# Routing batches of eight pairs, and an extra key in place of the maximum under the attention denominators

### Which function is being tuned?

```python
h = L0_tok(x)                                    # 128 images, 169 tokens each, 128 wide
h = h + attn(layernorm(h))
h = h + ffn(layernorm(h))
# attention, per image
score  = (sigmoid(x @ Wq) @ sigmoid(x @ Wv).T) / sqrt(128)
masked = where(triu(ones(s, s)), -inf, score)    # a query sees only earlier keys
rest   = softmax(masked[:, 1:, :])
attn   = concatenate([zeros(first row), rest])   # token 0 attends to nothing
out    = attn @ sigmoid(x @ Wk)
# experts, per token
probs  = softmax(x @ Ws + bs)                    # 8 experts
routes = argmax(probs)
out    = expert[routes](x) * max(probs)
```

### What does the change do?

Ten batches of four pairs (pairs 0 to 39) become five of eight; the later batches stay. For a batch of eight, the second half of the choice, the ranks and the place each come one step later than for a smaller one. The payload ring grows from 16 to 24 pairs; other buffers shrink or share storage, the ring of incoming token rows and that of expert weights from four to three. In the scores' bank one more row, a key with score -46 in scaled terms and a value of zero, is filled once; the products read 118 keys rather than 117, so a denominator is never zero, and the maximum with 1e-30 goes.

```diff
-BATCH = 4
-BATCHES = [(4 * b, 4) for b in range(14)] + [(56, 3), (59, 2), (61, 2), (63, 1)]
+BATCH = 8
+BATCHES = [(8 * b, 8) for b in range(5)] + [(40 + 4 * b, 4) for b in range(4)] + [(56, 3), (59, 2), (61, 2), (63, 1)]
...
+NO_KEY = -46.0 * 4.0 * float(np.sqrt(np.float32(D)))
...
-        RING = 4 * BATCH
-        HINS = 4
+        RING = 3 * BATCH
+        HINS = 3
+        KEYS = HEAD + 1
...
-        q1 = sb("tanh_q_plus_one", [128, 2, PAIR])
+        q1 = tqk[:, :, 0, :]
...
-        ex = sb("exp_logits", [128, BATCH, 3, EXPERTS])
+        ex = lb
...
-        INIT_V, INIT_SCORES, INITS = 1, 3, 14 + RING
+        INIT_V, INIT_SCORES, INITS = 1, 6, 17 + RING
...
-        W_FIRST, W_EVERY = 6, 5
+        W_FIRST, W_EVERY = 8, 5
...
+        def large(b):
+            return b is not None and pairs_of(b) > 4
+
+        def chosen_at(n):
+
+            b = batch_ending(n - 3)
+            if large(b):
+                return b
+            b = batch_ending(n - 2)
+            return None if large(b) else b
+
+        def placed_at(n):
+
+            b = batch_ending(n - 4)
+            if large(b):
+                return b
+            b = batch_ending(n - 3)
+            return None if large(b) else b
...
-                nc.vector.memset(s_ps[:, 0:E_COLS], MASKED).then_inc(s_init, 1)
+                for at, n, value in ((E_T, E_A, MASKED), (E_A, TOKENS, NO_KEY), (E_Z, TAIL, MASKED), (E_BT, TOKENS, NO_KEY)):
+                    nc.vector.memset(s_ps[:, at:at + n], value).then_inc(s_init, 1)
...
-                    nc.vector.tensor_scalar(den[:, 0, :], o[:, :, D], 1e-30, None, ALU.max).then_inc(s_den, 1)
-                    dve.wait_ge(s_den, 2 * p + 1)
-                    nc.vector.reciprocal(den[:, 1, :], den[:, 0, :]).then_inc(s_den, 1)
-                    dve.wait_ge(s_den, 2 * p + 2)
+                    nc.vector.reciprocal(den[:, :], o[:, :, D]).then_inc(s_den, 1)
+                    dve.wait_ge(s_den, p + 1)
...
-                    if (b := batch_ending(n - 3)) is not None:
+                    if (b := placed_at(n)) is not None:
                         place(b)
                     if (b := batch_ending(n - 2)) is not None:
                         choose_a(b)
+                    if (b := chosen_at(n)) is not None:
                         choose_b(b)
...
-                        nc.tensor.matmul(o_ps[0:HEAD, k * (D + 1):(k + 1) * (D + 1)], es[0:HEAD, at:at + HEAD],
-                                         vs[0:HEAD, k, :], start=True, stop=True)
+                        nc.tensor.matmul(o_ps[0:HEAD, k * (D + 1):(k + 1) * (D + 1)], es[0:KEYS, at:at + HEAD],
+                                         vs[0:KEYS, k, :], start=True, stop=True)
```

More of the change, by code:

```diff
@@ L687, in attention @@
         hin = sb("h_in", [128, HINS, 3, D])
-        den = sb("denominators", [128, 2, 3])
+        den = sb("denominators", [128, 3])
         pay = sb("payload", [128, RING, 3, PAY])
@@ L699, in attention @@
         oh = sb("one_hot", [128, TILES + 1, EXPERTS], BF16)
-        ex = sb("exp_logits", [128, BATCH, 3, EXPERTS])
+        ex = lb
         se = sb("sum_exp", [128, 2, BATCH, 3])
-        rr, rro, pos = (sb("ranks", [128, TILES, EXPERTS]), sb("own_rank", [128, TILES, EXPERTS]),
-                        sb("position", [128, TILES]))
+        rr, pos = sb("ranks", [128, TILES, EXPERTS]), sb("position", [128, TILES])
+        rro = rr
         idx = sb("row_index", [128, 4, TILES], I32)
-        w_ffn = sb("w_ffn_f32", [128, 4, EXPERTS * D])
-        b2 = w_ffn[0:96, 1:4, :]
-        b2_mid = sb("b2_middle", [96, EXPERTS * D], BF16)
+        W_RING = 3
+        w_ffn = sb("w_ffn_f32", [128, W_RING, EXPERTS * D])
+        b2 = w_ffn[0:96, 0:3, :]
+        b2_mid = w_ffn[0:96, 0, 0:EXPERTS * D // 2].bitcast(BF16)
         qk_ps = kept.psum[:, 0:2, 0:PAIR]
@@ L724, in attention @@
         s_cs, s_ws0 = sem("w_s_means"), sem("w_s_centred")
-        s_w = [sem(f"w_part_loaded{i}") for i in range(4)]
+        s_w = [sem(f"w_part_loaded{i}") for i in range(W_RING)]
         s_sc = [sem(f"scattered{i}") for i in range(4)]
-        INIT_V, INIT_SCORES, INITS = 1, 3, 14 + RING
+        INIT_V, INIT_SCORES, INITS = 1, 6, 17 + RING
         CHOICE, PLACE = 6, 5
@@ L758, in w_part @@
             names, c = ("w2_hi", "w2_lo") if i >= FC else ("w1_hi", "w1_lo"), i % FC
-            return w_ffn[:, i % 4, :], ffn[names[0]][c][:, :], ffn[names[1]][c][:, :], i
+            return w_ffn[:, i % W_RING, :], ffn[names[0]][c][:, :], ffn[names[1]][c][:, :], i
         with nc.Block() as block:
@@ L775, in load_w @@
                 def load_w(i):
-                    if 1 <= i < 4:
+                    if i < W_RING:
                         sp.wait_ge(s_b2_step, 7)
-                    if i >= 4:
-                        sp.wait_ge(s_w_lo, i - 3)
+                    else:
+                        sp.wait_ge(s_w_lo, i - W_RING + 1)
                     src, c = a["w2" if i >= FC else "w1"], i % FC
-                    sp.dma_start(w_ffn[:, i % 4, :], src[:, c * EXPERTS * D:(c + 1) * EXPERTS * D])\
-                        .then_inc(s_w[i % 4], 16)
+                    sp.dma_start(w_ffn[:, i % W_RING, :], src[:, c * EXPERTS * D:(c + 1) * EXPERTS * D])\
+                        .then_inc(s_w[i % W_RING], 16)
                 for p in range(PAIRS):
@@ L787, in _ @@
                         sp.dma_start(b2[:, 0, :], a["b2"].broadcast_to([96, EXPERTS * D])).then_inc(s_b2, 16)
-                        load_w(0)
                     if p == 8:
-                        for i in range(1, 4):
+                        for i in range(W_RING):
                             load_w(i)
-                    i, at = divmod(p - W_FIRST - 6, W_EVERY)
-                    if at == 0 and 0 <= i < 4:
-                        load_w(i + 4)
+                    i, at = divmod(p - W_FIRST - 5, W_EVERY)
+                    if at == 0 and 0 <= i < 2 * FC - W_RING:
+                        load_w(i + W_RING)
                 plan.sync(sp)
@@ L867, in _ @@
                         whole, hi, lo, i = part
-                        act.wait_ge(s_w[i % 4], 16 * (i // 4 + 1))
+                        act.wait_ge(s_w[i % W_RING], 16 * (i // W_RING + 1))
                         nc.scalar.activation(hi, whole, ACT.Copy, scale=W_SCALE).then_inc(s_w_hi, 1)
@@ L880, in more_inits @@
                     nc.vector.memset(v1[:, :, :, D:D + 1], 2.0).then_inc(s_init, 1)
-                    nc.vector.memset(o_ps[96:128, 0:3 * (D + 1)], 0.0).then_inc(s_init, 1)
+                    nc.vector.memset(o_ps[96:128, 0:3 * (D + 1)], 1.0).then_inc(s_init, 1)
                     nc.vector.memset(t_ps[:, 0:3 * D], 0.0).then_inc(s_init, 1)
@@ L912, in split_b2 @@
                         dve.wait_ge(s_b2_step, 3)
-                        nc.vector.tensor_copy(b2_mid[:, :], rest).then_inc(s_b2_step, 1)
+                        nc.vector.tensor_copy(b2_mid, rest).then_inc(s_b2_step, 1)
                     if n == 5:
                         dve.wait_ge(s_b2_step, 4)
-                        nc.vector.tensor_tensor(rest2, rest, b2_mid[:, :], ALU.subtract).then_inc(s_b2_step, 1)
+                        nc.vector.tensor_tensor(rest2, rest, b2_mid, ALU.subtract).then_inc(s_b2_step, 1)
                         dve.wait_ge(s_b2_step, 5)
@@ L931, in add_attended @@
                     dve.wait_ge(s_ops, p + 1)
-                    nc.vector.tensor_scalar(den[:, 0, :], o[:, :, D], 1e-30, None, ALU.max).then_inc(s_den, 1)
-                    dve.wait_ge(s_den, 2 * p + 1)
-                    nc.vector.reciprocal(den[:, 1, :], den[:, 0, :]).then_inc(s_den, 1)
-                    dve.wait_ge(s_den, 2 * p + 2)
+                    nc.vector.reciprocal(den[:, :], o[:, :, D]).then_inc(s_den, 1)
+                    dve.wait_ge(s_den, p + 1)
                     dve.wait_ge(s_hin[p % HINS], 48 * (p // HINS + 1))
-                    b = batch_of(p)
-                    if b >= 4:
-                        dve.wait_ge(s_sc[b % 4], scattered(b - 4))
+                    if p >= RING:
+                        b = batch_of(p - RING)
+                        dve.wait_ge(s_sc[b % 4], scattered(b))
                     for k in range(3):
@@ L942, in add_attended @@
                             out=pay[0:N[k], p % RING, k, 0:D], in0=o[0:N[k], k, 0:D],
-                            scalar=den[0:N[k], 1, k:k + 1], in1=hin[0:N[k], p % HINS, k, :],
+                            scalar=den[0:N[k], k:k + 1], in1=hin[0:N[k], p % HINS, k, :],
                             op0=ALU.mult, op1=ALU.add)
@@ L1000, in choose_a @@
                     lg = lg_ps[:, 0:n * TR].rearrange("p (j k x) -> p j k x", j=n, k=3)
+                    if b >= 1:
+                        dve.wait_ge(s_place, PLACE * (b - 1) + 1)
                     nc.vector.tensor_tensor(lb[:, 0:n, :, :], lg, rs, ALU.mult).then_inc(s_lb, 1)
@@ L1143, in attend @@
                     for k, at in enumerate((E_A, E_B)):
```

(8 more changed lines are left out.)

### Where does the old version spend its time?

The page is one execution under the profiler, slowest core; times in us unless marked ns, Lnnn a source line. Parts: engine busy times, 40 slices in busy tenths (PEclk is TensorE's granted clock), DMA queues, the critical chain, the costliest instruction groups (busy, mean ns, idle before and its releaser), DMA issues. The chain is left out here.

```text
span 914.1 us, 27036 instructions
## 1 busy us (share of the span) xinstructions
PE 816.5 (89%) x7876; PEld 751.3 (82%) x7889; DVE 727.9 (80%) x2874; ACT 600.5 (66%) x1378; POOL 581.3 (64%) x670
## 2 busy tenths in 40 slices
PE   3569999999699999999999999249999999999994
PEld 2569999999488888989889999238999999999983
DVE  5779999999678777777777778737888888888872
ACT  2658999999544444444444444038899898989982
POOL 3429999999204655666656557705666666687764
PEclk9779999999799999999999999669999999999997
DMA  9957988984414333322222222322332323233320
GB/s 357 426 204 271 327 305 286 332 292 172 146 32 127 98 87 93 89 77 68 68 73 74 70 70 59 98 56 64 86 88 83 90 76 86 76 90 85 90 71 5
DMA packets 74800, 122.20 MB, mean 134 GB/s; under 512 B 14845, under 2 KB 63359, under 8 KB 72026
## 3 DMA queue, kind: packets, MB, share of 16 engines
q1 hardware_dynamic: 60058, 98.06, 32.3%
q0 software_dynamic: 14080, 22.55, 8.2%
q10 hardware_dynamic: 576, 0.54, 0.2%
HBM read 85.77 MB, written 36.29 MB: 134 GB/s over the span
## 5 line engine op out<-in xcount | busy, mean ns | idle before, releaser
L807 POOL DMA_INDIRECT rows_by_expert<-attn_payload,attn_row_index x192 | 194.5, 1013 | 162.6 <-DVE attn_row_index L1060 108.4
L1406 POOL DMA_INDIRECT out<-ffn_out_rows,ffn_rows x184 | 201.6, 1096 | 108.0 <-DVE ffn_x_n L1467 64.9
L618 PE MATMUL bank<-tok_scaled_weights,tok_x_row 128*128 128x128 f32 x1216 | 144.8, 276 | 4.0 <-DVE tok_scaled_weights L539 3.5
L618 PEld LDWEIGHTS bank<-tok_scaled_weights,tok_x_row 128*128 128x128 f32 x1216 | 140.6, 192 | 7.4 <-DVE tok_scaled_weights L539 6.1
L1435 ACT ACTIVATE ffn_gelu<-bank,b_sb 128x256 f32<-128x256 f32 x368 | 143.8, 481 | 2.6 <-PE bank L1536 2.6
L406 POOL TENSOR_SCALAR tok_scaled_weights<-tok_w,tok_gamma 128x128 f32<-128x128 f32 x169 | 116.7, 700 | 23.1 <-PE bank L603 19.3
L1552 PE MATMUL bank<-w_hi,ffn_gelu_hi 128*128 x736 | 131.1, 219 | 0.0
L1484 DVE TENSOR_TENSOR ffn_gelu_lo<-ffn_gelu,ffn_gelu_hi 128x1024 f16<-128x1024 f32 x92 | 112.7, 1225 | 22.7 <-ACT ffn_gelu_hi L1446 20.6
L1554 PE MATMUL bank<-w_hi,ffn_gelu_lo 128*128 x736 | 130.3, 219 | 0.0
L1553 PE MATMUL bank<-w_lo,ffn_gelu_hi 128*128 x736 | 130.2, 219 | 0.0
L336 ACT ACTIVATE tok_scaled_weights<-tok_w,tok_gamma 128x128 f32<-128x128 f32 x355 | 115.6, 388 | 19.1 <-PE bank L603 8.9
(11 more groups left out here) (206 smaller groups left out, 1976.1 us busy)
## 6 DMA issues: line engine op xcount, KB each, us to landing
tok_x_row<-x_tiles SPq DMA_DIRECT2D x13, 3328.0 KB, 12.3
ffn_rows<-rows_by_expert SPq DMA_DIRECT2D x92, 132.0 KB, 2.2
hnT<-x_img SPq DMA_DIRECT2D x8, 1352.0 KB, 22.2
h_rows<-tok_h_row SPq DMA_DIRECT2D x13, 832.0 KB, 13.1
attn_h_in<-h_rows SPq DMA_DIRECT2D x64, 117.0 KB
attn_w_ffn_f<-w SPq DMA_DIRECT2D x8, 512.0 KB, 3.9
attn_h_in<-h_rows SPq DMA_DIRECT2D x128, 26.0 KB
rows_by_expert<-attn_payload,attn_row_index POOLq DMA_INDIRECT x192
```

Source lines behind the costliest of these rows:

```text
L618: last = nc.tensor.matmul(o, tile(t, k), wg[:, t % 4, k, :], start=False, stop=k == TILES_IN - 1 and i == n - 1)
L807: nc.gpsimd.indirect_dma_start(out=kept.by_expert[:, :], out_offset=bass.IndirectOffsetOnAxis(ap=idx[0:n, b % 4, 3 * j + k:3 * j + k + 1], ...
L1406: nc.gpsimd.indirect_dma_start(out=out[:, :], out_offset=bass.IndirectOffsetOnAxis(ap=pay[:, j % SLOT_UNROLL, k, D + 3:D + 4].bitcast(I32) ...
```

### What were the times without the change?

| what | us |
|---|---|
| median of three runs (915.11 to 915.66) | 915.21 |
| the profiled execution's own time | 916.01 |
| its span in the profile | 914.1 |
| PE (TensorE matmul) busy in the span | 816.5 |
| DVE (VectorE) busy | 727.9 |
| ACT (ScalarE) busy | 600.5 |
| POOL (GpSimd) busy | 581.3 |

### What happened to the run time?

New time over old: 1.0024, so close to no change.

The kernel after the change takes 917.84 us, the median of 11 runs (916.87 to 919.13), beside 915.48 us (914.41 to 916.61, 11 runs) for the kernel before on the same chip. The ratio is 1.0024, with a 95% interval of 1.0016 to 1.0032: slower by about 2.4 us. The profiled executions took 917.17 us (span 915.2) and 916.01 us (span 914.1).

A forecast was written before the change was run, and what follows sets the result against it. The prediction took TensorE to bound the attention stage. With 0.6 us added at the start, 0.2 at the end and about a microsecond in between given back, and the ranks near nothing, it forecast 914.7 us, range 912.4 to 916.6.

The forecast's parts named there:

- In the attention stage TensorE is the limit: Attention stage: TensorE is busy 38.94 and 40.00 of 40 us in two windows, while VectorE has nine to ten free.
- TensorE's waits: Attention stage: the setup wait grows by 0.6 us; small waits later shrink by a microsecond or two as VectorE gets freer.
- VectorE's steps: End of the attention stage: they lie on the path, and the last pair's missing maximum gives back some 0.2 us.
- The maximum: Under the attention denominators: 157 ns per pair on VectorE, 64 give back 10.0 us, beside TensorE's work.
- The danger named: Batches of eight: q plus one held back, TensorE waits 4 us in all, 919 us; slower by over 0.2% had chance 0.14.
- The start: Attention stage's start: 24 row numbers take 0.6 us more than sixteen, so TensorE's 0.48 us wait for VectorE's setup grows.
- The pace of the rank products: TensorE's rank products: five fewer save 0.5 us if weight load sets pace; if width does, 1.5 us more over five batches.
- the sum of the forecast: Attention stage: 0.6 us added at the start, 0.2 at the end and about a microsecond between given back, ranks near nothing.

### Why was the prediction wrong?

The forecast was 914.7 us (912.4 to 916.6), about the time before; the kernel took 917.84 us, 0.24% slower than the 915.48 us of before.

**The main cause.** The end of the attention stage is set by GpSimd, by its last scatter and by the DRAIN behind it (an instruction at the end of GpSimd's queue, for which all engines wait). Batches of eight ("eights") made the scatter 0.33 us later and the DRAIN 1.96 us longer, which is the 2.28 us that the stage lost. With the eights taken back alone and the rest of the change kept, the kernel took 914.40 us, 0.9997 [0.9988, 1.0006] of before, where the change took 1.0024 [1.0016, 1.0032]. The two parts, read from the traces, with times of the stage counted from its first product:

- The scatters. One takes 0.99 us and 0.30 to the next, 1.30 in all, and an eight brings 24 at once, and the first of them waits for the eighth pair: the first scatter of all starts at 304.97 us in place of 282.85, and GpSimd idles some 10 us ahead of each later eight. When the fifth eight is placed, at 471.08, 96 scatters are left, and they run without a gap to 596.02. The computing engines reach their end 2.24 us earlier than before (the product for the plan, TensorE's last of the stage, at 345.00 us of the stage against 347.24), but the last scatter goes out 0.33 us later (353.33 against 353.00). By an estimate 0.7 us of that lies in one long scatter, the first of the fifth eight, which took 1.69 us in place of 0.99; without it the last one would have come some 0.4 us earlier than before, still without most of what the computing engines gained. This part is shown by size: with four eights the queue empties at 525 us, and the last scatter comes 1.92 us earlier than with five, with nearly the same computing time (344.76).
- The DRAIN of GpSimd at the stage's end: 5.95 us against 3.99, or +1.96. That it changes when only the list of batches changes is shown (3.99 with fours, one eight and two eights, 5.95 with four and five eights, 2.03 with three eights and threes, 8.40 with twos, always 192 scatters, one profiled execution each); what in the batching does so is open.

So the eights are not bad in themselves. With one eight at the start the kernel took 912.90 us, 0.9966 [0.9954, 0.9979] of before: GpSimd has caught up long before the end, the DRAIN is 3.99 us, and the 3 us by which its last scatter goes out earlier (349.90 us of the stage against 353.00) reach the time.

**The step that failed** is the first, "In the attention stage TensorE is the limit", with all that the sum built on it: its terms were TensorE's waits, and, at the end, VectorE's steps, which were put on the path. GpSimd's scatters and its DRAIN stood in no term. Yet the trace of before had them: the last one at 595.65 us, 5.76 us behind TensorE's product for the plan, after 24 with no gap, and the next stage's start 6.85 us behind that. Up to 565.56 us the view holds for the kernel before: there GpSimd last waits, 2.01 us, for a batch to be placed, and from there on its 24 scatters set the end. With five eights it waits for no batch from 471.08 us on. GpSimd was busy for only 23.85 of 40 us in the window that the forecast read, and that mean hid that it has to be done at one moment, the end. An eight's 24 scatters are 31 us of work in the 41 us of eight pairs, against 15.6 in 20 for a four: the same share, but it starts later. That the DRAIN would grow could be read from no row of before; without its 1.96 us the kernel would have taken some 915.9 us by an estimate, a number inside the range that would have been right by luck, as 2.2 us gained by the computing engines would have been lost again to the scatters.

**The maximum.** The forecast had its 10.0 us "beside TensorE's work, not on the path that sets the end". That is half wrong, though it isn't why the kernel got slower. With the maximum put back under the eights the product for the plan came at 346.77 us of the stage, 1.77 later, where it came at 344.99 to 345.22 in all three kernels of five eights without it. The kernel took 1.0041 [1.0027, 1.0055] of before in place of 1.0024 [1.0016, 1.0032], two intervals that overlap. So of the 10.0 us of VectorE that were counted as free, nearly 2 were on the path of the computing engines.

**The danger named**, that VectorE's long operations in an eight hold back q plus one, did not come: TensorE's waits for it fell from 2.8 to 0.3 us. Its time, 919 us, lay near the measured one by another way.

**The sizes that held.** The start: 24 row numbers took 1.70 us in place of 1.15, and TensorE's wait for the setup grew from 0.48 to 1.15 us, where 0.6 was forecast. The pace of the rank products: 98 ns per weight load, 205 ns at 96 columns and 250 at 200, on the forecast's slope. Whether load or width sets their pace was not separated. The computing engines' end came 2.24 us earlier, where the sum of the forecast had them some 0.5 earlier: the gain that it counted on was there, and larger, but it was not what set the end.

### What carries over to other kernels?

When a change makes batches larger, write down for the engine at the end of the chain (here the one that issues the transfers) how much work is left when the last large batch arrives, and at what pace it goes; compare that with the time that is left, not with its busy share. Here large batches early and batches of four late kept the savings without the queue: one batch of eight pairs at the start gave 0.34% where five lost 0.24%. Smaller still was no help: with batches of two the kernel took 1.53% longer than before. And a stage that ends in a meeting of all engines ends with the slowest one's last instruction, so look at what follows the last useful one too.

### What did the runs show of the hardware?

**GpSimd's DRAIN at the end of a stage has steps.** With 192 scatters each it took 2.03, 3.99, 5.95 or 8.40 us, and in the kernel after with a wait or a memset added 5.95 and 6.08. The first three, 2026, 3986 and 5946 ns, are 1960 ns apart; the fourth, 8396 ns, is not on that step. At the end of the tokens stage, which has no scatters, it took 0.96 us. The runs rule out the number of waits (13 or 18 gave 5.95), the number of batches (18 gave both 3.99 and 2.03), a full queue at the end (with four eights there were gaps, and 5.95) and work that holds up GpSimd's next instruction (the memset ran at once). What sets it stays open. The DMA engines' busy share is 0.00 from 598.0 to 603.5 us of the kernel after, while its DRAIN runs.

**The end of a scatter's record isn't its landing.** The last one's record ends at 596.02 us, and its landing is signalled at 597.44, some 1.4 us later. In the Trainium skill, "Perfetto Trace Analysis", section "DMA Instruction — SWDGE (GPSIMD)", the end of such a record is told as the moment at which descriptors are made, not that at which data has moved; the trace agrees, with these 1.4 us.

**Some scatters are long, and they overlap one VectorE instruction.** Most take 0.99 us. Of the 46 that took over 1.3 us in the traces of all eleven kernels, 45 overlap VectorE's instruction for the low half of a part of the experts' weights (L1107 of the kernel after, 1.22 us, eight times in the stage); the other is the first scatter of the kernel with batches of two. In the kernel after, the five that start inside that instruction end 0.85 to 0.88 us after it ends, and the four that had begun before it kept their 0.99 us. It looks as if such a scatter were held until VectorE is done; no run moved the instruction, so that is not shown.
